# Output projection of an attention kernel in split high and low parts, with the residual and the denominator signal moved

**Profiler page.** One profiled execution on the slowest core, in us unless ns is written; L12 is line 12 of the kernel. 1 busy time (PEld: TensorE's weight loads), 2 busy tenths in 40 slices (PEclk: granted clock), 3 DMA queues, 4 the chain that ended last, 5 costly groups with the idle time before them and its releaser, 6 DMA issues.

```text
span 1209.5 us, 35318 instructions
## 1 busy us (share of the span) xinstructions
PE 1126.5 (93%) x14064; PEld 817.6 (68%) x14064; DVE 843.9 (70%) x1798; ACT 791.4 (65%) x1302; POOL 486.7 (40%) x499
## 2 busy tenths in 40 slices
PE   7999999999999878899999999999999999999995
PEld 6888888888888755566566566566566566566553
DVE  5767777777677644567677677677677677777775
ACT  6777676776777526666666766766766766766741
POOL 3212112112121013535655655655654654654632
PEclk9999999999999988999999999999999999999998
DMA  8333433433334222131333333323233223322112
GB/s 286 135 131 104 142 118 113 147 104 133 127 104 147 96 92 97 64 114 60 99 104 105 98 104 102 98 101 105 98 99 107 97 98 109 96 99 74 43 41 70
DMA packets 59149, 128.85 MB, mean 107 GB/s; under 512 B 4112, under 2 KB 45584, under 8 KB 50912
## 3 DMA queue, kind: packets, MB, share of 16 engines
q1 hardware_dynamic: 58176, 125.27, 30.7%
q0 software_dynamic: 784, 2.43, 0.6%
q10 hardware_dynamic: 144, 0.52, 0.1%
HBM read 73.68 MB, written 54.53 MB: 106 GB/s over the span
## 4 chain that ended last, share of the span: by engine, by line
PE 70%; ACT 10%; DVE 8%; POOL 4%; issue 3%; DMA 3%; SPq 1%; POOLq 0%; ACTq 0%; DVEq 0%
PE bank L1116 11%; PE bank L1105 8%; PE bank L1107 7%; PE bank L1106 7%; PE bank L1342 6%; PE bank L1328 6%; PE bank L1192 5%; PE bank L1309 4%; POOL ef L425 2%; DVE stab L868 2%; PE bank L1377 2%; ACT ef L647 2%; PE bank L1291 2%; ACT vw L625 2%; ACT vw L629 2%
## 5 line engine op out<-in xcount | busy, mean ns | idle before, releaser
L1116 PE MATMUL bank<-pbH,kq 64*128 64x256 f32 x2048 | 231.6, 299 | 25.0 <-DVE stab L868 19.3
L1116 PEld LDWEIGHTS bank<-pbH,kq 64*128 64x128 f32 x2048 | 171.8, 186 | 96.4 <-issue 35.9
L612 ACT ACTIVATE e<-bank 128x1024 f32<-128x1024 f32 x128 | 124.1, 1021 | 122.1 <-PE bank L1313 122.1
L533 ACT ACTIVATE ef<-bank,negc 128x1024 f32<-128x1024 f32 x128 | 142.7, 1115 | 72.0 <-DVE negc L758 70.8
L868 DVE TENSOR_REDUCE stab<-bank 128x16 f32<-128x1024 f32 x128 | 154.3, 1218 | 48.7 <-PE bank L1116 47.2
L758 DVE TENSOR_REDUCE negc<-bank 128x1 f32<-128x1024 f32 x128 | 150.7, 1219 | 2.4 <-PE bank L1116 1.1
L1116 PE MATMUL bank<-pbN,kq 64*128 64x256 f32 x1024 | 144.8, 279 | 0.0
L365 POOL COPY xsum<-xsp 128x2 f32 (+1 forms) x31 | 5.7, 185 | 307.4 <-ACT xHL L505 307.4
L1342 PE MATMUL bank<-wos,oT 128*128 128x256 f32 x496 | 120.4, 386 | 0.0
L1342 PEld LDWEIGHTS bank<-wos,oT 128*128 128x128 f32 x496 | 90.7, 190 | 22.1 <-issue 11.6
L382 POOL TENSOR_TENSOR rstd<-rstd,mhalf 128x4 f32<-128x4 f32 x32 | 32.4, 1014 | 169.2 <-DVE rstd L929 169.2
(11 more groups left out here) (202 smaller groups left out, 2760.5 us busy)
## 6 DMA issues: line engine op xcount, KB each, us to landing
xsplit<-xHL SPq DMA_DIRECT2D x32, 1024.0 KB, 4.8
xHL<-xsplit SPq DMA_DIRECT2D x32, 1024.0 KB, 4.9
xs<-in_x SPq DMA_DIRECT2D x32, 512.0 KB, 6.0
xs<-in_xt SPq DMA_DIRECT2D x31, 512.0 KB, 5.6
out<-ef SPq DMA_DIRECT2D x15, 1024.0 KB, 8.2
bias_rows<-bhl SPq DMA_DIRECT2D x32, 128.0 KB, 1.7
bst<-bias_rows SPq DMA_DIRECT2D x128, 16.0 KB
out<-ef SPq DMA_DIRECT2D x2, 512.0 KB, 2.9
```

Source lines behind the costliest of these rows:

```text
L533: act.activation(ef[par][:, t, :].rearrange("p (g e f) -> p e g f", g=EH, e=2), bank[:, b:b + 2, :].rearrange("p e (g f) -> p e g f", g=EH ...
L612: act.activation(e2[g][:, 2 * jj:2 * jj + 2, :], bank[:, 2 * jj:2 * jj + 2, :], ACT.Exp).then_inc(s["be"], 1)
L1116: last = pe.matmul(bank[:, b + e, cols_], k_[h_, g, rows_], p_[h_, :], start=n == 0, stop=n == 2)
```

**Old kernel.**

- median of 3 runs: 1210.88 us (1209.61 to 1215.05)
- profiled execution, own time: 1211.34 us
- its span, first to last instruction: 1209.5 us
- mean granted TensorE clock: 0.989
- TensorE matmuls busy: 1126.5 us (93%)
- VectorE busy: 843.9 us (70%)
- ScalarE busy: 791.4 us (65%)
- GpSimd busy: 486.7 us (40%)
- chain that ended last: TensorE, ScalarE, VectorE, GpSimd: 70%, 10%, 8%, 4%

**Computes.**

```python
qf = softmax_kernel(q, proj, is_query=True)      # ratio*(exp(dd - diag - stab) + KERNEL_EPS), stab = rowwise max
kf = softmax_kernel(k, proj, is_query=False)
k_sum = jnp.sum(kf, axis=-2)
d_inv = 1.0 / jnp.einsum('bhnm,bhm->bhn', qf, k_sum)
context = jnp.einsum('bhnm,bhnd->bhmd', kf, v)
out = jnp.einsum('bhnm,bhmd,bhn->bhnd', qf, context, d_inv)
out = out.transpose(0, 2, 1, 3).reshape(b, n, e)
return out @ Wo.T + bo
...
x = _layernorm(x + _L0_attn_ref(x, ...), axis=-1)
x = _layernorm(x + _L0_ffn_ref(x, ...), axis=-1)
```

**Patch.** The heads' outputs of a chunk are no longer one float32 tile `oT`. ScalarE rounds them to `oH` (`bhigh`), GpSimd subtracts to get `oL` (`blow`), and `y` is three rounded products with the weights `woH` and `woL`, which are made once. The tiles of the key and value weights, free by then, hold `oH` and `woH`, `woL`. The residual `xs + bo` of a chunk is made at the end of the step before, ahead of `ln1`, rather than in the middle of its own step. `numden` is cut into `den` and `num` with a semaphore each; on the second group `num` stands behind the fourth query unit. ScalarE's evacuation of the second numerator moves behind `pl1`. At the change from the first phase to the second, the first queries, the value and bias sums and the last context sum are reordered.

```diff
 GpSimd
             def bnorm(d, g):
                 pl.wait_ge(s["bru"], 2 * d + g + 1)
                 pl.wait_ge(s["bnm"], 2 * d + g + 1)
-                need(pl, "byr", 2 * d)
-                pl.tensor_tensor(oT[:, g, :], nrec[g], nsum[g], ALU.mult).then_inc(s["bot"], 1)
+                pl.tensor_tensor(nsum[g], nrec[g], nsum[g], ALU.mult).then_inc(s["bot"], 1)
+
+            def blow(d, g):
+                pl.wait_ge(s["boh"], 2 * d + g + 1)
+                pl.tensor_tensor(oL[:, g, :], nsum[g], oH[g].bitcast(F32), ALU.subtract).then_inc(s["bol"], 1)
...
                 if k.b:
                     bnorm(c - 1, 0)
-                if k.a:
-                    residual(2 * i + r // 2, r % 2, c)
                 if k.b:
                     bscale(c - 1, 1)
+                    if r % 2:
+                        blow(c - 1, 0)
                     bnorm(c - 1, 1)
+                    if r % 2 == 0:
+                        blow(c - 1, 0)
+                    blow(c - 1, 1)
...
+                if k.q:
+                    residual(k.ni, k.npar, k.n)
                 if k.b:
                     ln1(c - 1)
...
 ScalarE
+            def bhigh(d, g):
+                act.wait_ge(s["bot"], 2 * d + g + 1)
+                need(act, "byr", 2 * d)
+                act.activation(oH[g], nsum[g], ACT.Identity).then_inc(s["boh"], 1)
...
             def bln(d, g, ctx_b=None, bk=DN):
 
-                act.wait_ge(s["bnr"], 2 * d + g + 1)
+                act.wait_ge(s["bnd"], 2 * d + g + 1)
...
                     bln(d, 1)
                     brec(d, 1)
-                    bevac(d, 1)
                 if k.p:
                     pl1(c - 2)
+                if k.b:
+                    bevac(d, 1)
+                    bhigh(d, 0)
...
                     f4(k.f3)
+                if k.b:
+                    bhigh(d, 1)
                 if k.q:
                     query(k.n, k.npar, 1)
...
 TensorE
+            def y_tile(bk, t):
+                dst = bank[:, bk, (t % 2) * E:(t % 2 + 1) * E]
+                for g in range(EH):
+                    last = split3(dst, oH[g][:, t * P:(t + 1) * P], oL[:, g, t * P:(t + 1) * P], woH[:, g, :],
+                                  woL[:, g, :], g == 0, g == EH - 1)
+                return last
...
             def y(d, n, a):
 
                 if n == 0:
-                    pe.wait_ge(s["bot"], 2 * d + 2)
+                    pe.wait_ge(s["bol"], 2 * d + 2)
...
                 for t in range(2 * n, 2 * n + 2):
-                    for g in range(EH):
-                        last = pe.matmul(bank[:, Y_BANK[n], (t % 2) * E:(t % 2 + 1) * E],
-                                         oT[:, g, t * P:(t + 1) * P], wos[:, g, :], start=g == 0, stop=g == EH - 1)
+                    last = y_tile(Y_BANK[n], t)
                 last.then_inc(s["byr"], 1)
...
                 if k.b:
-                    numden(c - 1, 1)
+                    den(c - 1, 1)
                 if k.a:
                     query_unit(c, par, 3)
+                if k.b:
+                    num(c - 1, 1)
...
-            query_first()
+            pe.wait_ge(s["stage_free"], 3)
+            pe.wait_ge(s["ed"], T * (NC - 1) + 2)
+            query(0, 0, 0, 0)
+            query(0, 0, 0, 1)
+            cmin_row(NC)
+            vproj(NC, 0, 0)
+            scales(NC)
+            for t in range(1, T):
+                vproj(NC, 0, t)
+            value_bias()
+            value_sums()
             pe.wait_ge(s["sc1"], 2)
-            pe.wait_ge(s["bo_done"], 1)
             run_steps(pe, step2)
```

More of the change, by code:

```diff
@@ L132, in performer_kernel @@
         e2 = [sb(f"e2_{i}", [P, 4, CH]) for i in range(EH)]
-        oT = sb("oT", [P, EH, CH])
+        oL = sb("oL", [P, EH, CH], F32R)
         perm = e2[1][:, 0, :].rearrange("p (a n) -> p a n", a=4)
@@ L142, in performer_kernel @@
         nrec = [vw[:, EH + g].rearrange("p h d -> p (h d)") for g in range(EH)]
+        oH = [t[:].rearrange("p g e -> p (g e)") for t in wsplit["wk"]]
+        woH, woL = wsplit["wv"]
         nsum = [wvsum[:, 1, :], sb("nsum1", [P, CH])[:]]
@@ L172, in performer_kernel @@
             aqp aqH aqsq aqL add amx abr abH abL bwr axr
-            kcp kcs kcd k1r k1d k2d css cst csd csr csa
-            bdd be bnr bln brc brt bne bnm bru bna bot byr bz bst bve bve0 brs brs0 bx1 plr pld p2r p2d
+            kcp kcs kcd k1r k1d k2d ncl css cst csd csr csa
+            bdd be bnd bnr bln brc brt bne bnm bru bna bot boh bol wod woe byr bz bst bve bve0 brs brs0 bx1 plr pld p2r p2d
             f1r f1q f1d f2r f2m f2s f2e f2t f2n f2a f3r f3d f4r f4d f5r f5d f5l f6r f6z f6st f6ve f6ve0 f6rs f6rs0 f6o gsum xt2 halfA halfB""".split()
@@ L247, in performer_kernel, with q_bank @@
         Q_PAIR = [0, 2, 0, 2]
+        FIRST_Q_PAIR = [0, 4, 0, 4]
+        def q_bank(c, t):
+            return (FIRST_Q_PAIR if isinstance(c, int) and c == 0 else Q_PAIR)[t]
         Y_BANK = [TB, NB]
@@ L404, in bnorm_last @@
                 pl.wait_ge(s["bna"], 1)
-                pl.wait_ge(s["byr"], 2 * LAST)
-                pl.tensor_tensor(oT[:, 0, :], nrec[0], rden[0], ALU.mult).then_inc(s["bot"], 1)
+                pl.tensor_tensor(nsum[0], nrec[0], rden[0], ALU.mult).then_inc(s["bot"], 1)
+                blow(LAST, 0)
             def context(b):
@@ L463, in _ @@
             context(0)
+            residual(0, 0, 0)
             run_steps(pl, step2)
@@ L550, in _ @@
             step1(NC - 1, 1, 0, ahead=False)
-            step1(NC, 0, 0, front=False)
             def kcopy(b):
@@ L697, in _ @@
             query(0, 0, 1)
+            step1(NC, 0, 0, front=False)
+            act.wait_ge(s["dTr"], NC)
             squares(0)
@@ L701, in _ @@
             act.wait_ge(s["fsc"], 1)
-            act.wait_ge(s["cxe"], NC)
             kcopy(0)
+            act.wait_ge(s["vr"], 2 * NC)
+            act.activation(woH[:], wos[:], ACT.Identity).then_inc(s["wod"], 1)
             run_steps(act, step2)
@@ L712, in _ @@
             bnewton(LAST, 1)
+            bhigh(LAST, 0)
+            act.wait_ge(s["xt2"], 1)
+            act.activation(oH[1], nsum[1], ACT.Identity).then_inc(s["boh"], 1)
             x1_out(LAST - 1, X1[1], 0, 8 * (B - 2), [0, 1])
@@ L810, in _ @@
             step1(NC - 1, 1)
-            step1(NC, 0, front=False)
+            dve.wait_ge(s["crr"], NC)
+            dve.tensor_reduce(crow[:], bank[96:97, SB, P:2 * P], AX, ALU.min).then_inc(s["crd"], 1)
             dve.wait_ge(s["c_load4"], 16 * 6)
             dve.wait_ge(s["c_load3"], 16 * 10)
-            dve.tensor_reduce(nstab[:], ncs[:], AX, ALU.min).then_inc(s["nst"], 1)
             dve.wait_ge(s["xsd"], NC)
@@ L817, in _ @@
             dve.tensor_tensor(xsb[:], xs2[:, :, :, 0], xs2[:, :, :, 1], ALU.add).then_inc(s["xsbd"], 1)
+            dve.wait_ge(s["cbd"], NC)
+            dve.tensor_copy(ncs[:, NC - 1:NC], bank[:, XB, CB:CB + 1]).then_inc(s["ncl"], 1)
+            dve.scalar_tensor_tensor(
+                warg[:].rearrange("p (t h) -> p t h", h=H),
+                bank[:, XB, 256:384].rearrange("p (t h) -> p t h", h=32)[:, :, 0:H],
+                bank[:, XB, CB:CB + 1],
+                negc[1][:].unsqueeze(2).to_broadcast([P, T, H]),
+                ALU.subtract, ALU.add).then_inc(s["wargd"], 1)
+            dve.wait_ge(s["ncl"], 1)
+            dve.tensor_reduce(nstab[:], ncs[:], AX, ALU.min).then_inc(s["nst"], 1)
             def query(n, par, o):
@@ L825, in _ @@
             query(0, 0, 1)
+            for t in range(T):
+                if t == 0:
+                    dve.wait_ge(s["wd"], NC)
+                dve.wait_ge(s["vr"], 2 * (NC - 1) + t // 2 + 1)
+                dve.tensor_tensor(
+                    vw[:, t, :, 0:D],
+                    bank[:, VB + t // 2, (t % 2) * E:(t % 2 + 1) * E].rearrange("p (h d) -> p h d", d=D),
+                    vw[:, t, :, D:2 * D], ALU.mult).then_inc(s["vd"], 1)
             dve.wait_ge(s["bo_ready"], 1)
-            dve.tensor_tensor(bo2[:], bank[:, FB, 0:E], bo2[:], ALU.add).then_inc(s["bo_done"], 1)
+            dve.tensor_tensor(bo2[:], bank[:, SB, E:2 * E], bo2[:], ALU.add).then_inc(s["bo_done"], 1)
@@ L828, in _ @@
             dve.wait_ge(s["svr"], 1)
             dve.tensor_scalar(svs[:].rearrange("p b g -> p g b"),
-                              bank[:, MB, 0:4 * B].rearrange("p (g b) -> p g b", b=B),
+                              bank[:, XB, CB + 16:CB + 16 + 4 * B].rearrange("p (g b) -> p g b", b=B),
                               colsb[:, 6:7], EPS, ALU.add, ALU.mult).then_inc(s["svd"], 1)
[L832 to L841, removed]
+            def last_context():
+                dve.wait_ge(s["cxr"], NC)
+                dve.tensor_copy(ctxs[:, NC - 1, :], bank[:, XB, 0:E])
+                dve.tensor_reduce(csum[:, NC - 1, :], bank[:, XB, 0:E].rearrange("p (q m) -> p q m", m=M), AX,
+                                  ALU.add).then_inc(s["cxe"], 1)
@@ new lines, in batch_sums @@
+            def batch_sums():
```

(93 more changed lines are left out.)

**Effect.** The kernel now needs 3.5% more time.

The changed kernel took 1254.7 us (median of 4 runs, 1250.23 to 1258.31), against 1212.04 us for the kernel before beside it. The ratio is 1.0349, 95% interval 1.0307 to 1.0391: slower by about 43 us, where 1186 us was forecast.

What follows compares the result with a forecast made beforehand. TensorE, busy most of each step, was taken as the bound, its order tied to ScalarE's Exp and VectorE's row maxima. Savings of 14 + 2 + 6 + 5 - 2 = 25 us gave 1186 us, range 1172 to 1200.

Steps and rivals of the forecast that it cites:

- the moved residual "makes room": On GpSimd ahead of y: moving the residual makes room for the last subtraction, like a 1.29 us operation.
- the longer chain ahead of the projection: Before y in the second phase: ScalarE's rounding and a last subtraction, charged 2 us in all.
- The projection itself: Each half of y on TensorE: about 1.4 us instead of 1.99 us, saving up to 0.55 us per half.
- the first half: First half of y, ahead of the first pairs with nothing else due: 0.45 us saved, 14 us over 32 chunks.
- the second half's saving: Second half of y: mostly becomes a wait for the two Exp before the next pairs, 2 us counted in all.
- The bias matmuls' wait for the pooled-row copy: Pooled-row copy now preceding the numerator's evacuation: takes a third of the 19.1 us wait, 6 us.
- The change of phases: Between first and second phase: loses a 2.4 us wait and some idle time near it, 5 us together.
- a way to a slower kernel: Rounding and subtractions end late before y, residual delays layer norm: 1.2 us a step, 38 us, about 1224; slower chance 0.05.

**Why the prediction was wrong.**

In short: moving GpSimd's 2.38 us residual addition to the end of the step put it over VectorE's layer norm moments, and cutting the output projection into three products made TensorE's loop so long that its instructions are fetched again each time round (9 packets of 16 KB in each turn, none before). Each makes TensorE stand still for about 2 us, in the changed kernel nearly every such wait is followed by a stretch at a lower clock, and together they turn a projection that is itself faster into 43 us of loss.

- **The step that failed: the moved residual "makes room".** The prediction charged 2 us in all for the longer chain ahead of the projection and took the residual's new place as free. In the changed kernel the residual runs from 805.07 to 807.45 us, and VectorE's first moments operation, which takes 0.17 us by itself, begins at 805.32 us and takes 2.15 us. VectorE's next row maximum comes at 809.36 us, and TensorE waits 1.7 to 2.1 us for it in every second step. With the residual back in its old place the operation takes 0.17 us again and the kernel 1230.2 us, 24.5 us less than 1254.7. With a residual of half the size, in the same place, the operation shrinks by the same 1.1 us and the kernel takes 1228.5 us. Moved alone, in the kernel before, the residual costs 12.4 us (1225.6 us): there it shuts the moments out for 1.0 to 1.3 us, no wait for row maxima in the loop is over 1.0 us, and the clock stays at 1.00. So it is the length of the GpSimd operation that VectorE sits out, and the other explanation, that the longer chain of rounding was to blame, is no more than a part. The Trainium skill, page "SBUF — State Buffer", section "SBUF: two separate sides", states that of a VectorE instruction with two SBUF inputs and a GpSimd instruction that reads SBUF, the one that starts first has the ports they share for its whole length, and the other fully blocks. The trace agrees: the moments (two SBUF inputs) end with the residual, at 807.47 against 807.45 us, while batch norm statistics (one input) ran beside it at their usual 1.41 us for four, at 829.87 us.

- **The step that was missing: the size of TensorE's loop.** The sum priced the products and not their number. One loop of four steps has 844 matmul and 845 weight load records with the cut projection and 813 and 813 with the plain one. (The edit adds 32 of each; some records are missing.) With the first, the instruction queue shows 77 packets and TensorE waits 2.2 to 2.4 us for issue once in each loop, five times in the profile; with the plain projection there are 31 packets and no such wait inside the loop. The packets lie in the loop: from 675 to 1135 us there are 43 in the changed kernel, 9 of 16 KB in each turn, and none in the kernel before or with the plain projection. When eight matmuls of 8 columns were added to each step of a kernel with the plain projection, for 846 records of either kind, packets went from 31 to 77, waits of 1.9 to 2.3 us came up once in each loop, and the time rose from 1225.6 to 1245.5 us. Of these 20 us about 9 are, by estimate, the added matmuls' own (64 groups of four, 0.14 us each from 803.16 to 803.30 us); the other 11 go with the waits for issue, which sum to 10.6 us. The Trainium skill, page "Runtime: NRT & Kernel Launch", section "Instruction fetch mechanics", states that a taken branch to instructions outside of the two pages held on chip forces a fetch of the target before execution goes on. The packets and the one wait in each loop agree with the fetch. As to two pages the trace differs: the kernel before came round in a loop of 813 matmul and 813 weight load records without a packet. The size at which the fetching begins is shown here only as between 813 and 844 pairs of records, with the kernel's waits on semaphores besides.

- **What the prediction did not have at all: the clock.** Behind the 1.89 us wait the granted clock was 0.71 for 5.8 us, which is 1.7 us of TensorE's full-speed work lost, about as much as the wait itself; behind a wait for issue it was 0.54 for 3.7 us, again 1.7 us. In the changed kernel this happened behind 17 of the 18 waits of 1.7 to 2.4 us between 565 and 1157 us (not behind the one of 1.70 us, nor behind one of 1.76 us at 485.78 us). Where the wait was 1.3 to 1.5 us (plain projection, residual late) it stayed 1.00. Length alone does not settle it: behind waits for issue the clock fell in three of five cases with the residual back (waits of 2.0 to 2.4 us), in two of five with the eight small matmuls added to each step (1.9 to 2.3 us), and in five of five with the half residual (1.9 to 2.7 us). What decides between them was not taken apart. Over 500 to 1140 us the granted clock was 1.00 before, 0.96 in the changed kernel, 0.99 with the residual back, 0.98 with half of it and 1.00 with the projection plain. The two causes do not add: taking away either one gives back 24 us, and taking away both gives back 29 us, from 1254.7 to 1225.6 us. The falls of the clock can account for most of that, which is argued and not shown. As an estimate, the plain projection removes 17 falls of 1.7 us from the changed kernel and 3 from the kernel with the residual back, a difference of 24 us; measured, it gave back 23.9 us in the first and 4.6 us in the second, a difference of 19.3 us.

- **The projection itself was right in kind and mis-sized.** The prediction had a half at 1.4 us instead of 1.99 us. (Their difference is 0.59 us, where it wrote 0.55.) From its start to the start of what follows, a half takes 1.6 us (798.71 to 800.30 and 801.43 to 803.05 us) against 1.8 to 1.9 us before (789.77 to 791.59 and 792.73 to 794.65 us). So 0.2 to 0.3 us are saved, 0.23 us and not 0.45 us in the first half: 1.99 us was the length of a merged record with its overlapping end, and 1.4 us left out the 0.2 us from the last product to the next operation. That the second half's saving mostly turns into a wait for the two Exp was right in kind: TensorE waits 0.24 us for them at 829.35 us with the shorter half.

- **The charge of 2 us for rounding and subtraction was too small.** With the residual back in its old place the projection waited 1.2 us for the subtraction in every second step, 18.8 us in all. It did so with the plain projection as well (18.7 us); that kernel took 1225.6 us and so stayed 12 us above the kernel before. With the residual late that wait falls away and the shut-out takes its place. The residual has a price in both places.

- **The gains beside it were about there.** The bias matmuls' wait for the pooled-row copy fell from 19.1 to 9.9 us (6 us were counted), but a wait of 10.1 us for another copy behind it, `aT`, came up, which had no term and stays with both edits put back. The change of phases saved more than the 5 us forecast: the first feature matmuls of the second phase begin at 440.66 us and not at 452.84 us, 12.2 us earlier. From there to the end the changed kernel takes 812.0 us against 756.7 us, 55.4 us more, and 55.4 less 12.2 is the 43 us measured.

- **The sum of a loop.** A loop of four steps took 99.0 us after and 90.9 us before, 8.1 us more. As an estimate from the rows: two waits for row maxima of 1.9 us where they were 0.6 us, 2.6 us; one wait for issue, 2.3 us; three stretches at a low clock, 5.1 us; less eight halves of the projection at up to 0.3 us, 2.4 us. That is 7.6 us. The low clock's share rests on the assumption that its lost work was all on the path, which no run isolated; the waits for `gs` and `aT`, which nearly cancel, are left out.

- **The range.** The prediction did name a way to a slower kernel, at 1224 us, but through the chain of rounding; the measured time lies 30 us beyond it. Neither the fetching of the loop's instructions nor the falls of the clock were among its terms.

**What to carry to other kernels.**

Before a GpSimd operation on SBUF is moved "out of the way", look at which VectorE operations with two SBUF inputs will run beside it: the cost is the GpSimd operation's remainder, put on VectorE, however small VectorE's own operation is. Before a matmul in a loop is cut into several, count TensorE's instructions in the loop body, and after the change look at whether the instruction queue moves packets while the loop turns. And price a new wait of TensorE by what the clock did behind waits of that length, since in the changed kernel 1.9 us mostly went with another 1.7 us of lost clock, while 1.3 to 1.5 us left the clock at 1.00; waits of 1.9 to 2.3 us for issue in other kernels of this case did either.

**What the hardware showed that was not expected.**

- A VectorE operation on 4 elements a partition took up to 2.35 us instead of 0.17 us, and ended within 0.05 us of the GpSimd operation beside it (655.69 to 658.04 us beside a residual that ended at 658.01 us).
- 32 more matmuls and as many weight loads in a loop of 813 records of each turned a loop without any issue wait into one with a wait of 1.9 to 2.3 us each time round, and 31 instruction packets into 77: 9 in each turn, where there had been none from 675 to 1135 us.
- The granted clock fell to 0.68 to 0.71 over the next 5.4 to 5.8 us behind 17 of 18 waits of TensorE of 1.7 to 2.4 us in the changed kernel, and did not fall behind one of 1.3 us in the same step of a kernel with the plain projection.
